# Writing sorted edge keys to memory element by element instead of through a transpose, in a four-layer graph kernel

## The chip, the core and the metric

The kernel runs on one core of a Trainium2 chip. The time is device microseconds of one execution. Before the change three runs gave 2556.15, 2560.03 and 2562.58 us; their median is 2560.03 us.

## The reference

Four graph layers run one after the other over 10,000 nodes with 512 features and 2,500 edges: a two-layer attention convolution, a weighted convolution, an equivariant message layer and an edge MLP, each followed by a residual and a layer norm.

```
x = layernorm(x + gat_twice(x, edge_index))          # h = x @ W1, softmax over the edges of a node, sums by dst
x = layernorm(x + relu(segment_sum((x @ W)[src] * edge_weight, dst)))
x = layernorm(x + painn(x, src, dst, edge_attr_20, edge_weight, edge_attr_4))
x = layernorm(x + segment_sum(relu([x[src], x[dst]] @ W.T + b), src))
```

Every sum over edges is a sum over equal keys (`dst` or `src`), so the kernel sorts the edges by both keys. The edges are padded to 2,560, that is 20 tiles of 128.

## The kernel before, in words

The program is a row of stages with a barrier of all engines between them. Everything that the change touches stands in the first, `dense_and_prep`, which ends near 485 us of the span.

Its main work is `h = x @ W1`. The nodes come in blocks of 256, called macros here, and the loop index `i` stands for two of them (m = 2i and 2i+1). For each macro SyncE (SP) loads `x_in` (L253, 512 KB) into one of two buffers; VectorE splits it into a rounded part and a rest (`splits`, L575 and L577); TensorE multiplies (L420 to L422, three products for each slice; two tiles of 128 nodes for a macro); ScalarE copies the sums out of PSUM (L489, one for a tile); VectorE forms the attention sums (L591); SP stores the rows `h` (L260, two for a macro) and the attention sums `al` (L264, one). Each of these waits for the one ahead of it by semaphore. TensorE needs the rest `x_lo` of a macro before it starts that macro. SP issues in program order from one queue: within a macro it loads macro m+2, then stores macro m. `splits(m)` waits for macro m-2 to have left TensorE and for its load.

Beside it runs the preparation of the edges, written by hand into each engine's order between passes of the loop. GpSimd scatters the edge records by rank into `rec_d` and `rec_s`, reads them back sorted as `srt[0]` and `srt[1]` (128 partitions, 20 tiles, 8 fields; field 0 is the key) and the heads of the tiles, `head`, and later scatters the node order (L380). VectorE works on them from L700.

Three vectors of the sorted keys are wanted in memory by later stages: `row_d` and `row_s` (the keys of each order; place 0 of each tile of 128 is given the key of place 127) and `scan_row`, the keys of the first order as they are. In memory they lie in order of place, in SBUF a tile's 128 places are 128 partitions. So before the change the keys are copied together (`key_col`, L708), turned by TensorE against an identity matrix (L470), copied out of PSUM by VectorE as 20 and 40 rows of 128 keys (L786 to L788), and stored by SP (L300 to L302), after pass 12 of the loop. The transpose stands in TensorE's order after pass 11, right ahead of the two small products (L473, L474) that sum up the counts.

`row_d`, `row_s` and `scan_row` are first read in the second stage (L913, L873).

Of the kernel before, what the change touches and what calls it, by code (L numbers as in the profile page):

```python
# [25 lines left out]
ALU = mybir.AluOpType  # L26
ACT = mybir.ActivationFunctionType

P = 128
# [4 lines left out]
ET = -(-E // P)  # L34
EP = ET * P
# [38 lines left out]
def node_tiles(m):  # L74

    return range(1 if isinstance(m, int) and 2 * m + 1 >= TILES else 2)


def dense_and_prep(nc, sem, x_t, w, avec, h_out, al_out, ends_row, ends_col, ew_col, rec_d, rec_s, scan_row, row_d, row_s,
# [19 lines left out]
    with ExitStack() as ctx:  # L99
        sb = Space(nc, "g1", held.end)  # L100
# [34 lines left out]
        srt = [sb(f"srt{o}", [P, ET, REC]) for o in range(2)]  # L135
        nxt = [sb(f"nxt{o}", [P, ET, REC]) for o in range(2)]
        ends = sb("ends", [1, 2, REC])
        head = sb("head", [1, 2, ET, REC])
        ident = sb("ident", [P, P])
        key_col = sb("key_col", [P, 2, ET])  # L140
        mask_row = sb("mask_row", [2 * ET, P])
        key_row = sb("key_row", [ET, P])
        zero = sb("zero", [P, FREE])
        ones = sb("ones", [P, P])
        r_i = sb("r_i", [P, ET], I32)
# [14 lines left out]
        base = sb("base", [P, 3])  # L160
# [28 lines left out]
        f_ps = [ps(f"f_ps{s}", [P, PER, 4 * F]) for s in range(4)]  # L189
# [18 lines left out]
        const_done = sem("prep_const_done")  # L208
        lower_set = sem("prep_lower_set")
# [5 lines left out]
        headed = [sem(f"prep_headed{o}") for o in range(2)]  # L215
        sorted_in = sem("prep_sorted_in")
        rows_out = sem("prep_rows_out")
        keys_set = sem("prep_keys_set")
        keys_turned = sem("prep_keys_turned")
        keys_out = sem("prep_keys_out")  # L220
        scat_done = sem("prep_scat_done")
        mapped = sem("prep_mapped")
        marked = sem("prep_marked")
# [14 lines left out]
        u_done = sem("filt_u_done")  # L238
        u_stored = sem("filt_u_stored")

        CONST = 9
        by_place = lambda rows: rows.rearrange("(t p) k -> p t k", p=P)
        in_row = lambda row: row.rearrange("(t p) -> p t", p=P)

# [3 lines left out]
        with nc.Block() as block:  # L248

            @block.sync  # L250
            def _(sp):
                def load(m, s):
                    sp.dma_start(x_in[s][:, :, :],  # L253
                                 x_t[:, bass.ds(m * G, G)].rearrange("(c p) n -> p c n", p=P)).then_inc(x_loaded[s], 16)

                def store(m, s):
                    for j in node_tiles(m):
                        sp.wait_ge(evac_done, 2 + 2 * m + j + 1)
                        sp.sem_inc(passed, 1)
                        sp.dma_start(h_out[bass.ds(m * G + j * P, P), :], h_sb[2 * s + j][:, :]).then_inc(h_stored[2 * s + j], 16)  # L260
                    n = len(node_tiles(m))
                    sp.wait_ge(al_done, 32 + 16 * m + 8 * n)
                    sp.sem_inc(passed, 1)
                    sp.dma_start(al_out[bass.ds(m * G, n * P), :].rearrange("(j p) k -> p j k", p=P),  # L264
                                 al_sb[s][:, 0:n, :]).then_inc(al_stored[s], 16)

                def loop(start, stop):
                    with sp.Fori(start, stop) as i:
                        for s in range(2):
                            m = 2 * i + s  # L270

                            sp.wait_ge(lo_done, m + 1)
                            sp.sem_inc(passed, 1)
                            load(m + 2, s)
                            store(m, s)

                load(0, 0)
                for k in range(2):
                    sp.dma_start(w_raw[:, k, :], w[k * P:(k + 1) * P, :]).then_inc(w_in[k], 16)
                load(1, 1)  # L280
                for k in range(2, KC):

                    sp.wait_ge(w_lo_done, k - 1)
                    sp.dma_start(w_raw[:, k % 2, :], w[k * P:(k + 1) * P, :]).then_inc(w_in[k % 2], 16)
                sp.dma_start(a_rows[:, :, :], avec.partition_broadcast(P)).then_inc(a_in, 16)
                def load_w2(k):
                    if k >= 2:

                        sp.wait_ge(w2_lo_done, k - 1)
                    sp.dma_start(w_raw[:, k % 2, :], w2[k * P:(k + 1) * P, :]).then_inc(w2_in[k % 2], 16)  # L290

                loop(0, W2_FROM - 2)
                for g in range(GROUPS):
                    sp.wait_ge(u_done, g + 1)
                    sp.dma_start(u_tab[g * PER * P:(g + 1) * PER * P].rearrange("(t p) k -> p t k", p=P),
                                 u[g][:, :, :]).then_inc(u_stored, 16)

                loop(W2_FROM - 2, W2_FROM)
                sp.wait_ge(keys_out, 3)
                sp.dma_start(row_d.rearrange("(t p) -> t p", p=P), mask_row[0:ET, :]).then_inc(rows_out, 16)  # L300
                sp.dma_start(row_s.rearrange("(t p) -> t p", p=P), mask_row[ET:2 * ET, :]).then_inc(rows_out, 16)
                sp.dma_start(scan_row[1:EP + 1].rearrange("(t p) -> t p", p=P), key_row[:, :]).then_inc(rows_out, 16)  # L302
                for n in range(W2_PASSES):
                    load_w2(2 * n)
                    load_w2(2 * n + 1)
                    loop(W2_FROM + n, W2_FROM + n + 1)
                loop(W2_FROM + W2_PASSES, PASSES - 1)
                for s in range(2):
                    store(MACROS - 2 + s, s)
                for s in range(4):  # L310
                    sp.wait_ge(h_stored[s], 16 * len(range(s, TILES, 4)))
                for s in range(2):
                    sp.wait_ge(al_stored[s], 16 * PASSES)
                sp.wait_ge(u_stored, 16 * GROUPS)
                sp.wait_ge(rows_out, 16 * 3)

            @block.gpsimd
            def _(pool):
# [8 lines left out]
                pool.iota(own_i[:, :], [[1, TILES]], base=0, channel_multiplier=TILES).then_inc(const_done, 1)  # L327
                pool.memset(ones[:, :], 1.0).then_inc(const_done, 1)
                pool.memset(lower[:, :], 1.0).then_inc(lower_set, 1)
                pool.memset(ident[:, :], 0.0).then_inc(lower_set, 1)  # L330
                pool.wait_ge(lower_set, 2)
                pool.affine_select(out=ident[:, :], in_=ident[:, :], compare_op=ALU.not_equal, fill=1.0,
                                   base=0, pattern=[[-1, P]], channel_multiplier=1).then_inc(const_done, 1)

                pool.affine_select(out=lower[:, :], in_=lower[:, :], compare_op=ALU.is_gt, fill=0.0,
                                   base=0, pattern=[[-1, P]], channel_multiplier=1).then_inc(const_done, 1)
# [7 lines left out]
                pool.dma_start(y[:, :, :], attr4_col).then_inc(f_loaded, 16)  # L344
                pool.wait_ge(const_done, CONST)
                pool.wait_ge(v, 1)
# [41 lines left out]
            def _(pe):  # L388
# [74 lines left out]
                for g in range(4, GROUPS):  # L463
                    factors(g)
                loop(RANKED + 5, RANKED + 7)

                pe.wait_ge(keys_set, 2)
                pe.wait_ge(const_done, CONST)
                pe.wait_ge(u_done, 3)
                pe.transpose(f_ps[2][0:2 * ET, 0, 0:P], key_col[:, :, :].rearrange("p o t -> p (o t)"),  # L470
                             ident[:, :]).then_inc(keys_turned, 1)
                pe.wait_ge(kinds_done, 1)
                pe.matmul(f_ps[1][:, 0, 0:4], lower[:, :], count_of[:, :], start=True, stop=False)  # L473
                pe.matmul(f_ps[1][:, 0, 0:4], ones[:, :], first_of[:, :], start=False, stop=True).then_inc(summed_up, 1)  # L474
                loop(RANKED + 7, PASSES - 1)
# [76 lines left out]
            def _(dve):  # L552
# [7 lines left out]
                def settle():  # L560

                    dve.wait_ge(v, steps)
# [64 lines left out]

                dve.wait_ge(const_done, CONST)
                dve.wait_ge(cols_in, 32)
# [74 lines left out]
                for o in range(2):  # L704
                    step(dve.tensor_copy(srt[o][0:1, 1:ET, :], head[:, o, 1:ET, :]))
                settle()
                for o in range(2):
                    dve.tensor_copy(key_col[:, o, :], srt[o][:, :, 0]).then_inc(keys_set, 1)  # L708
                for o in range(2):
                    key = srt[o][:, :, 0]  # L710
                    step(dve.tensor_tensor(is_last[:, o, :], key, nxt[o][:, :, 0], ALU.not_equal))
# [69 lines left out]
                step(dve.tensor_tensor(away[:, 0, :], away[:, 1, :], own[:, :], ALU.subtract))  # L781
                body(RANKED + 6)

                dve.wait_ge(keys_turned, 1)
                turned = f_ps[2][0:2 * ET, 0, :]
                dve.tensor_copy(mask_row[:, 1:P], turned[:, 1:P]).then_inc(keys_out, 1)  # L786
                dve.tensor_copy(mask_row[:, 0:1], turned[:, P - 1:P]).then_inc(keys_out, 1)
                dve.tensor_copy(key_row[:, :], f_ps[2][0:ET, 0, 0:P]).then_inc(keys_out, 1)  # L788
                dve.wait_ge(summed_up, 1)
                step(dve.scalar_tensor_tensor(shift[:, :], f_ps[1][:, 0, 0:3], -1.0, base[:, :], ALU.add, ALU.subtract))  # L790
                step(dve.tensor_copy(n_ends[:, :], f_ps[1][:, 0, 3:4]))
# [2135 lines left out]
def graph_layers(nc, x_t, x, ends_row, ends_col, ew_col, attr20_t, attr4_col, w1, a1, b1, w2, a2, b2, wfc, bfc,  # L2927
# [29 lines left out]
    class Hold:  # L2957
# [9 lines left out]
    held.side = sb("side", [P, ET, TAB])  # L2967
    held.end = sb.end
    stage(dense_and_prep, x_t, w1, a1, h1, al1, ends_row, ends_col, ew_col, rec_d, rec_s, scan_row, row_d, row_s, map_d, map_s,
          perm_tab, slot_tab, attr20_t, pw1, pb1, pw2b, attr4_col, u_tab, w2, held)  # L2970
    stage(node_layers, held, h1, al1, scan_row, row_d, tab_d2, tab_s, map_d, map_s, slot_tab, b1, a2, h2, al2,
# [43 lines left out]
```

## Time and profile before

| | |
|---|---|
| median of three runs | 2560.03 us |
| the profiled execution's own time | 2562.58 us |
| its span, first to last instruction | 2560.6 us |
| TensorE busy | 2336.7 us, 91% |
| VectorE busy | 1621.1 us, 63% |
| mean granted clock of TensorE | 0.949 |

The span is divided into 40 slices of 64 us by the page; the first stage is the first seven and a half. The page's list of costly groups is sorted by busy time and shows the products. An instruction that occurs once or twice, as those of this change do, is found only in the timeline of a short stretch.

### The profile page before, as it was taken

What the parts mean: (1) busy time and instruction counts of PE and PEld (TensorE: products, weight loads), DVE (VectorE), ACT (ScalarE), POOL (GpSimd) and SP (SyncE); (2) the same over time, 40 slices, a digit from 0 to 9 for tenths busy, and PEclk for the clock granted to TensorE, in tenths of its full rate; (3) what the DMA queues carried; (4) which work ended last, traced back from release to release, by engine and by line L of the source; (5) the groups of instructions that cost most, each with busy time, mean ns of one, the idle gap of its engine ahead of it and who ended that gap; (6) DMA issues with size and microseconds to landing.
All of it is one profiled execution on the core that took longest, in us unless ns stands there. A gap on an engine that the chain in (4) does not pass through costs nothing. (4 is left out here: it accounts for less than half of the span.)

```text
span 2560.6 us, 34902 instructions
## 1 busy us (share of the span) xinstructions
PE 2336.7 (91%) x10787; PEld 1875.6 (73%) x10787; DVE 1621.1 (63%) x4787; ACT 1073.9 (42%) x1998; POOL 1038.7 (41%) x999
## 2 busy tenths in 40 slices
PE   6998999699999999999999999999999485883897
PEld 5877888588888888888888878878888353662565
DVE  7767777456668444443566458888888486353665
ACT  5951122123665222222556345555444253452343
POOL 2056376161222667034322125665544452640232
PEclk8999999899999999999999999999999798675898
DMA  5434556433675332222666445665444374443332
GB/s 185 142 134 122 186 177 178 155 94 113 238 253 208 108 97 79 91 95 84 218 242 235 159 161 196 196 205 196 159 161 155 121 235 160 125 138 135 105 98 66
DMA packets 176570, 397.10 MB, mean 155 GB/s; under 512 B 52087, under 2 KB 78494, under 8 KB 175486
## 3 DMA queue, kind: packets, MB, share of 16 engines
q0 software_dynamic: 65424, 184.83, 23.9%
q1 hardware_dynamic: 111002, 210.52, 23.2%
q8 instruction: 70, 1.15, 0.2%
q14 instruction: 74, 0.61, 0.1%
HBM read 224.84 MB, written 170.42 MB: 154 GB/s over the span
## 5 line engine op out<-in xcount | busy, mean ns | idle before, releaser
L1518 PE MATMUL g_h_ps<-held_w_hi,g_x_hi 128*128 128x512 f32 x1264 | 512.6, 406 | 2.5 <-DVE g_x_lo L1642 2.5
L1520 PE MATMUL g_h_ps<-held_w_hi,g_x_lo 128*128 128x512 f32 x1264 | 495.1, 392 | 0.0
L1519 PE MATMUL g_h_ps<-held_w_lo,g_x_hi 128*128 128x512 f32 x1264 | 493.6, 391 | 0.0
L1554 ACT ACTIVATE g_act_t<-g_t_ps,g_b_col 128x256 f32<-128x256 f32 (+1 forms) x640 | 261.8, 468 | 520.9 <-PE g_t_ps L1492 520.9
L1640 DVE CAST g_x_hi<-g_act_t 128x512 fp32r<-128x512 f32 (+1 forms) x320 | 166.1, 519 | 219.4 <-ACT g_act_t L1554 218.9
L591 DVE CUSTOM_DVE_ANT_0 g_prod<-g_h_sb,g_a_rows 128x256 f32<-128x256 f32 x632 | 224.9, 420 | 95.0 <-ACT g_h_sb L489 92.3
L1520 PEld LDWEIGHTS g_h_ps<-held_w_hi,g_x_lo 128*128 128x128 f32 x1264 | 237.6, 188 | 52.4
L1518 PEld LDWEIGHTS g_h_ps<-held_w_hi,g_x_hi 128*128 128x128 f32 x1264 | 238.1, 188 | 46.3 <-DVE g_x_lo L1642 2.9
L1519 PEld LDWEIGHTS g_h_ps<-held_w_lo,g_x_hi 128*128 128x128 f32 x1264 | 238.6, 189 | 43.2
L1518 PE MATMUL g_h_ps<-fc_w_hi,g_x_hi 128*128 128x512 f32 x632 | 264.8, 419 | 2.9 <-DVE fc_w_lo L1734 2.2
L420 PE MATMUL g_h_ps<-g_w_hi,g_x_hi 128*128 128x512 f32 x616 | 242.5, 394 | 22.9 <-DVE g_x_lo L577 22.9
L1520 PE MATMUL g_h_ps<-fc_w_hi,g_x_lo 128*128 128x512 f32 x632 | 251.1, 397 | 0.0
L1519 PE MATMUL g_h_ps<-fc_w_lo,g_x_hi 128*128 128x512 f32 x632 | 250.8, 397 | 0.0
L421 PE MATMUL g_h_ps<-g_w_lo,g_x_hi 128*128 128x512 f32 x616 | 241.2, 392 | 0.0
L422 PE MATMUL g_h_ps<-g_w_hi,g_x_lo 128*128 128x512 f32 x616 | 241.1, 391 | 0.0
L1642 DVE TENSOR_TENSOR g_x_lo<-g_act_t,g_x_hi 128x512 fp32r<-128x512 f32 (+1 forms) x320 | 224.8, 702 | 11.0
L1567 ACT ACTIVATE g_h_sb<-g_h_ps 128x512 f32<-128x512 f32 x158 | 94.7, 599 | 308.5 <-PE g_h_ps L1520 308.4
L1492 PE MATMUL g_t_ps<-g_ident,g_x_in 128*128 128x128 f32 x1264 | 191.4, 274 | 18.5 <-DMA g_x_in<-h,held_perm 18.4
L1492 PEld LDWEIGHTS g_t_ps<-g_ident,g_x_in 128*128 128x128 f32 x1264 | 158.6, 141 | 61.9 <-issue 18.8
L489 ACT ACTIVATE g_h_sb<-g_h_ps 128x1024 f32<-128x1024 f32 x79 | 81.4, 1031 | 276.2 <-PE g_h_ps L422 253.0
L1658 DVE CUSTOM_DVE_ANT_0 g_prod<-g_h_sb,g_a_rows 128x256 f32<-128x256 f32 x320 | 116.7, 419 | 120.8 <-ACT g_h_sb L1567 120.7
L1378 POOL DMA_INDIRECT g_x_in<-h,held_perm x99 | 100.6, 1016 | 173.3 <-PE g_t_ps L1492 124.4
(395 smaller groups left out, 4370.3 us busy)
## 6 DMA issues: line engine op xcount, KB each, us to landing
h<-g_h_sb SPq DMA_DIRECT2D x158, 512.0 KB, 3.1
g_x_in<-h SPq DMA_DIRECT2D x59, 512.0 KB, 4.4
g_x_in<-in_dram SPq DMA_DIRECT2D x40, 512.0 KB
h<-g_rows_own SPq DMA_DIRECT2D x40, 512.0 KB, 4.8
x<-fc_x SPq DMA_DIRECT2D x20, 512.0 KB, 4.5
x<-conv_x SPq DMA_DIRECT2D x20, 512.0 KB, 3.2
x<-painn_normed SPq DMA_DIRECT2D x20, 512.0 KB
g_w_raw<-in_dram SPq DMA_DIRECT2D x12, 512.0 KB, 4.7
```

The lines of the kernel that those rows point to most:

```text
L420: pe.matmul(out, xh, wh, start=(k == 0), stop=False)
L421: pe.matmul(out, xh, wl, start=False, stop=False)
L422: last = pe.matmul(out, xl, wh, start=False, stop=(k == KC - 1))
L591: dve.tensor_tensor_reduce(prod[hd % 2][:, :], h_sb[2 * s + j][:, cols], a_rows[:, a, cols], 1.0, 0.0, ALU.mult, ALU.add, al_sb[s][:, j, a ...
L1492: last = pe.transpose(t_ps[f % 2][:, c, j * P:(j + 1) * P], x_in[s][j][:, k * P:(k + 1) * P], ident[:, :])
L1518: pe.matmul(out, xh, wh, start=(k == 0), stop=False)
L1519: pe.matmul(out, xh, wl, start=False, stop=False)
L1520: last = pe.matmul(out, xl, wh, start=False, stop=(k == KC - 1))
L1554: last = act.activation(act_t[:, k, 0:width], t_ps[f % 2][:, c, 0:width], ACT.Relu, bias=b_col[:, m // GM, k:k + 1])
L1640: dve.tensor_copy(hi, whole).then_inc(hi_done, 1)
L1642: dve.tensor_tensor(lo, whole, hi.bitcast(F32), ALU.subtract).then_inc(lo_done, 1)
L1658: dve.tensor_tensor_reduce(prod[hd % 2][:, :], h_sb[u % 3][:, cols], a_rows[:, a, cols], 1.0, 0.0, ALU.mult, ALU.add, al_sb[i % 3][:, a * ...
```

## The change

The transpose, the five copies around it, the identity matrix and the three stores of full rows go. In their place SP stores the keys straight out of `srt`, with five transfers in which each 4-byte key is a piece of its own: 127 partitions by 20 keys into `row_d` and again into `row_s` (place 0 of each tile is left out), 20 keys for each of them from the records in memory (place 0), and 128 by 20 keys into `scan_row`. They stand after the five stores of `u_tab` and ahead of passes 11 and 12 of the loop, behind a wait for VectorE's signal that `srt` is final.

```diff
@@ sync, after the stores of u_tab @@
+                sp.wait_ge(first_set, 1)
+                for o, (rec_in, row_out) in enumerate(((rec_d, row_d), (rec_s, row_s))):
+                    last_keys = by_place(rec_in[P - 1:P - 1 + EP])[0:1, :, 0:1].rearrange("p t k -> p (t k)")
+                    sp.dma_start(in_row(row_out)[1:P, :], srt[o][1:P, :, 0],
+                                   allow_slow_non_contiguous=True).then_inc(rows_out, 16)
+                    sp.dma_start(in_row(row_out)[0:1, :], last_keys, allow_slow_non_contiguous=True).then_inc(rows_out, 16)
+                sp.dma_start(in_row(scan_row[1:EP + 1]), srt[0][:, :, 0],
+                               allow_slow_non_contiguous=True).then_inc(rows_out, 16)
                 loop(W2_FROM - 2, W2_FROM)
-                sp.wait_ge(keys_out, 3)
-                sp.dma_start(row_d.rearrange("(t p) -> t p", p=P), mask_row[0:ET, :]).then_inc(rows_out, 16)
-                sp.dma_start(row_s.rearrange("(t p) -> t p", p=P), mask_row[ET:2 * ET, :]).then_inc(rows_out, 16)
-                sp.dma_start(scan_row[1:EP + 1].rearrange("(t p) -> t p", p=P), key_row[:, :]).then_inc(rows_out, 16)
@@ gpsimd, start @@
-                pool.memset(ident[:, :], 0.0).then_inc(lower_set, 1)
-                pool.wait_ge(lower_set, 2)
-                pool.affine_select(out=ident[:, :], in_=ident[:, :], compare_op=ALU.not_equal, fill=1.0,
-                                   base=0, pattern=[[-1, P]], channel_multiplier=1).then_inc(const_done, 1)
+                pool.wait_ge(lower_set, 1)
@@ tensor, after pass 11 @@
-                pe.wait_ge(keys_set, 2)
-                pe.wait_ge(const_done, CONST)
-                pe.wait_ge(u_done, 3)
-                pe.transpose(f_ps[2][0:2 * ET, 0, 0:P], key_col[:, :, :].rearrange("p o t -> p (o t)"),
-                             ident[:, :]).then_inc(keys_turned, 1)
                 pe.wait_ge(kinds_done, 1)
+                pe.wait_ge(u_done, 2)
@@ vector @@
-                for o in range(2):
-                    dve.tensor_copy(key_col[:, o, :], srt[o][:, :, 0]).then_inc(keys_set, 1)
+                dve.sem_inc(first_set, 1)
...
-                dve.wait_ge(keys_turned, 1)
-                turned = f_ps[2][0:2 * ET, 0, :]
-                dve.tensor_copy(mask_row[:, 1:P], turned[:, 1:P]).then_inc(keys_out, 1)
-                dve.tensor_copy(mask_row[:, 0:1], turned[:, P - 1:P]).then_inc(keys_out, 1)
-                dve.tensor_copy(key_row[:, :], f_ps[2][0:ET, 0, 0:P]).then_inc(keys_out, 1)
```

SP's order before the change, from the stores of `u_tab` (its buffers carry the names `g_early_row` and `g_early_signs`) to the first load of pass 11:

```order
L295 DMA u_tab<-g_early_row_72 128x4x256 x2
L295 DMA u_tab<-g_early_row_73 128x4x256 x2
L295 DMA u_tab<-g_early_signs_74 128x4x256
L268 UNCONDITIONAL_BRANCH
L268 ISA
L253 ISA
L253 DMA g_x_in_58<-in_dram 128x4x256
```

And after the change (`g_srt_94` is `srt[0]`, `g_srt_95` is `srt[1]`):

```order
L289 DMA u_tab<-g_early_row_73 128x4x256 x2
L289 DMA u_tab<-g_early_signs_74 128x4x256
L294 DMA row_d<-g_srt_94 127x20x1
L296 DMA row_d<-rec_d 20x1
L294 DMA row_s<-g_srt_95 127x20x1
L296 DMA row_s<-rec_s 20x1
L297 DMA scan_row<-g_srt_94 128x20x1
L262 UNCONDITIONAL_BRANCH
L262 ISA
L247 ISA
L247 DMA g_x_in_58<-in_dram 128x4x256
```

Five transfers now stand ahead of the load of `x_in` and of every load and store that follows it. The three that they replace stood behind pass 12.

SP's order before the change at the place where those three were, between pass 12 and pass 13 (`g_w_raw` holds two slices of the second layer's weights):

```order
L264 DMA al<-g_al_sb_69 128x2x8
L268 REGISTER_ALU
L268 COMPARE_AND_BRANCH
L300 DMA row_d<-g_mask_row 20x128
L301 DMA row_s<-g_mask_row 20x128
L302 DMA scan_row<-g_key_row 20x128
L290 DMA g_w_raw<-in_dram 128x1024 x2
```

After the change nothing stands there between the last store of `al` and the loads of `g_w_raw`.

## Rows read from the trace of the kernel before

**Rows 1.** The page: busy time of each engine over the span.
```profile
PE 2336.7 (91%) x10787; PEld 1875.6 (73%) x10787; DVE 1621.1 (63%) x4787; ACT 1073.9 (42%) x1998; POOL 1038.7 (41%) x999
```
**Rows 2.** A window around the change's place; the first row names the columns.
```profile
core 0: us, PE busy (x) PEld busy (x) DVE busy (x) ACT busy (x) POOL busy (x), PEclk, DMA share, GB/s
280.00:320.00 40.00, 40.00 (x180) 33.10 (x180) 32.06 (x156) 7.19 (x7) 2.71 (x5) 1.00 0.66 216
```
**Rows 3.** Timeline of SP's issues (start us, us, what), 294 to 308 us.
```profile
294.36 3.36 SPq L295 DMA_DIRECT2D u_tab<-g_early_row  x4
297.77 1.31 SPq L295 DMA_DIRECT2D u_tab<-g_early_signs  x1
299.50 1.00 SPq L253 DMA_DIRECT2D g_x_in<-in_dram  x1
300.85 1.75 SPq L260 DMA_DIRECT2D h<-g_h_sb  x2
...
305.78 0.59 SPq L253 DMA_DIRECT2D g_x_in<-in_dram  x1
```
**Rows 4.** Timeline of ScalarE and VectorE: macro 22 leaves TensorE, macros 24 and 25 are split.
```profile
300.50 1.03 ACT L489 ACTIVATE g_h_sb<-g_h_ps 128x1024 f32<-128x1024 f32 x1 [4.34 <-PE g_h_ps L422]
...
305.86 0.69 DVE L575 CAST g_x_hi<-g_x_in 128x1024 fp32r<-128x1024 f32 x1 [1.45 <-PE g_h_ps L422]
306.59 1.23 DVE L577 TENSOR_TENSOR g_x_lo<-g_x_in,g_x_hi 128x1024 fp32r<-128x1024 f32 x1
315.20 0.28 DVE L786 COPY g_mask_row<-g_f_ps 40x127 f32<-40x127 f32 x1
...
315.67 0.14 DVE L790 SCALAR_TENSOR_TENSOR g_shift<-g_f_ps,g_base 128x3 f32<-128x3 f32 x1
...
319.47 0.69 DVE L575 CAST g_x_hi<-g_x_in 128x1024 fp32r<-128x1024 f32 x1 [0.28 <-DVE g_perm L814]
```
**Rows 5.** Timeline of TensorE between macro 23 and macro 24.
```profile
311.10 0.27 PE L470 MATMUL g_f_ps<-g_ident,g_key_col 128*40 128x128 f32 x1
311.20 0.28 PE L473 MATMUL g_f_ps<-g_count_of,g_lower 128*128 128x4 f32 x2
...
311.57 0.48 PE L420 MATMUL g_h_ps<-g_w_hi,g_x_hi 128*128 128x512 f32 x1
```
**Rows 6.** View by tile of `tab_d`: a load in 32-byte pieces, and its landing.
```profile
L1887 SPq DMA_DIRECT2D conv_tabs<-tab_d x1: 370/370/370, 2026.1 to 2026.1; - x1
...
DMA to landing us min/median/max: 3.3/3.3/3.3
```
**Rows 7.** View by line of L264: stores in 32-byte pieces, and their landing.
```profile
L264 SPq DMA_DIRECT2D al<-g_al_sb x40: 332/383/387, 41.2 to 484.6; - x40
...
DMA to landing us min/median/max: 1.4/1.6/4.0
```
**Rows 8.** Timeline of TensorE behind a wait for VectorE.
```profile
231.95 0.79 PE L420 MATMUL g_h_ps<-g_w_hi,g_x_hi 128*128 128x512 f32 x1 [7.61 <-DVE g_x_lo L577]
232.54 0.63 PE L421 MATMUL g_h_ps<-g_w_lo,g_x_hi 128*128 128x512 f32 x1
...
235.40 0.40 PE L422 MATMUL g_h_ps<-g_w_hi,g_x_lo 128*128 128x512 f32 x1
235.63 0.40 PE L420 MATMUL g_h_ps<-g_w_hi,g_x_hi 128*128 128x512 f32 x1
```
**Rows 9.** Windows of that wait and behind it, columns as in rows 2.
```profile
224.00:232.00 8.00, 0.39 (x3) 0.06 (x1) 7.60 (x43) 1.02 (x1) 4.50 (x5) 0.78 0.17 66
232.00:236.00 4.00, 4.00 (x11) 3.18 (x12) 4.00 (x25) 0.00 (x0) 3.08 (x4) 0.60 0.02 0
```
**Rows 10.** Timeline of VectorE at the copies of the keys.
```profile
223.03 0.27 DVE L708 COPY g_key_col<-g_srt 128x20 f32<-128x20 f32 x2
223.21 0.19 DVE L711 TENSOR_TENSOR g_is_last<-g_srt,g_nxt 128x20 f32<-128x20 f32 x1
```
**Rows 11.** Timeline of GpSimd at the end of the stage.
```profile
487.46 0.20 POOL L1352 MEMSET g_ident<- 128x128 f32 x1 [45.83 <-POOLq L2953]
```

More of the change, by code:

```diff
@@ L138, in dense_and_prep @@
         head = sb("head", [1, 2, ET, REC])
[L139 to L142, printed above, removed]
         zero = sb("zero", [P, FREE])
@@ L217, in dense_and_prep @@
         rows_out = sem("prep_rows_out")
-        keys_set = sem("prep_keys_set")
-        keys_turned = sem("prep_keys_turned")
-        keys_out = sem("prep_keys_out")
+        first_set = sem("prep_first_set")
         scat_done = sem("prep_scat_done")
@@ L239, in dense_and_prep @@
         u_stored = sem("filt_u_stored")
-        CONST = 9
+        CONST = 8
         by_place = lambda rows: rows.rearrange("(t p) k -> p t k", p=P)
@@ L314, in _ @@
                 sp.wait_ge(u_stored, 16 * GROUPS)
-                sp.wait_ge(rows_out, 16 * 3)
+                sp.wait_ge(rows_out, 16 * 5)
             @block.gpsimd
```

## The prediction

> **What bounds the kernel now.** I read the page first: TensorE is busy for 2336.7 of 2560.6 us, VectorE for 1621.1 [rows 1]. A share over the span says nothing of one stage, so I then read the window around the places that the change touches: from 280 to 320 us TensorE is busy for 40.00 of 40 us, at the full clock, and VectorE for 32.06 [rows 2]. The stage is bound by TensorE. What the change removes from VectorE and GpSimd is worth nothing there by itself; what delays TensorE costs its full length, since a barrier ends the stage and nothing later catches up. So the question is who feeds TensorE, and how close to late it is.
>
> That is the timeline of three engines. SP issues four stores of `u_tab`, a fifth, and only then the load of `x_in` for macro 24, at 299.50 [rows 3]. VectorE begins to split it at 305.86, after a wait of 1.45 us [rows 4]. The view puts the wait down to TensorE, but this split waits for two things: macro 22 off TensorE, which it was by 300.50, when ScalarE began to copy its last tile [rows 4], and the load. So it was the load, landed at about 305.8: 6.3 us after its issue, behind 2.5 MB of `u_tab`. The rest `x_lo` is ready at 306.59 + 1.23 = 307.82; TensorE starts macro 24 at 311.57 without a wait [rows 4, 5]. **The load of macro 24 has 311.57 - 307.82 = 3.75 us to spare.** It is just ahead of this load that the change puts its five transfers.
>
> **What the change removes.** On TensorE the transpose: the next product starts 311.20 - 311.10 = 0.10 us after it [rows 5]. On VectorE the two copies of the keys, 223.21 - 223.03 = 0.18 us [rows 10]; these lie in the one chain of VectorE that TensorE waits 7.61 us for, until 231.95 [rows 8], so they count in full. The three copies at L786, 315.67 - 315.20 = 0.47 us [rows 4], lie beside busy TensorE: 0, and they help what is said of the next split below. GpSimd's identity matrix goes; GpSimd does nothing here that TensorE waits for: 0. The three stores behind pass 12 go; nothing waits for their landing before the next stage: 0. The gain is 0.3 us, and the bounds on it, with all copies counted in full, are 0 and 0.8.
>
> **What it adds.** The wait for `first_set` is no wait: VectorE passes that point near 223 us [rows 10], SP reaches it after 299 [rows 3]. The transfers are another matter. Each piece is one key of 4 bytes, since neighbours in memory lie in different partitions. That makes 127 x 20 = 2540 pieces for `row_d`, the same for `row_s`, twice 20 for their first places, and 2560 for `scan_row`.
>
> The price of a piece. The trace has no 4-byte store of SP. The nearest rows are 32-byte pieces of the same queue: `conv_tabs` is 128 partitions by 20 places, 2560 pieces, 160 on each of 16 DMA engines, and lands after 3.3 us [rows 6]; a store of `al` is 256 pieces, 16 on each, and lands after 1.6 us [rows 7]. The difference is (3.3 - 1.6) / (160 - 16) = 11.8 ns a piece and engine. For bounds: from below, if the load's fixed part is not the store's 1.6 us but 2.0, my estimate of how far they can differ, (3.3 - 2.0) / 160 = 8 ns. From above, a `u_tab` store of 512 pieces of 1 KB holds SP for 1.31 us [rows 3], 32 pieces an engine, 41 ns a piece of 256 times the size. I take 11.8 ns, the row nearest in kind and count.
>
> How many engines share the pieces decides more. The transfers of rows 6 and 7 have 128 partitions, 8 for each engine. 127 is a prime: it can't be dealt out in equal shares to any number of engines but one (or 127). I take it that the two 127-row transfers run on one engine each, the same one, and that `scan_row` with its 128 rows is spread. No row here shows a transfer of 127 rows, so this is the step with the most risk. The Trainium skill speaks against the change at this point: its page "DMA: Bandwidth & Descriptors", in the section "Why a DMA increments its semaphore by 16 and not by 1", has a DMA use the largest number of engines up to 16 that divides the slowest dimension on both sides, and names 127 partitions as a case that gets one engine, on SP's path the lowest-numbered. No run here shows the rule yet. By it the sum stands as below; without it the transfers would be the 5.7 us of the first rival.
>
> On the one engine then: 2540 + 2540 + 160 of `scan_row` + 4 of the short ones = 5244 pieces, x 11.8 ns = **61.9 us**. The load of macro 24 has a sixteenth of its pieces on that engine, in the same queue behind them, and its semaphore counts only when all sixteen shares have landed. It lands 61.9 us later, at about 367.7. Whether SP itself is held in its issues or not doesn't matter to this sum: the stores of `h` and the load of macro 25 are behind in the same queue and need some 5 us afterwards, against 11 us of products (48 at 0.23 us [rows 8]) that TensorE then has.
>
> TensorE's wait: 61.9 - 3.75 = 58.1 us. Behind it the clock: after the wait of 7.61 us the products took 0.63 us instead of 0.40, at a granted clock of 0.60 over the window (part at 1.2, part at 2.4 GHz) [rows 8, 9]. Eight products stood between 231.95 and 235.40, 3.45 us, where 8 x 0.23 = 1.84 is usual: 1.6 us. I take the same here, with 0 and 4 as bounds since the wait is longer.
>
> What is late next: the split of macro 25. It began 319.47 - 307.82 = 11.65 us after the split of 24 had ended [rows 4], and takes 2 us more, while TensorE needs it 11 us after starting macro 24, 12.6 with the slow clock. In those 11.65 us are waits for ScalarE that fall away when its copies are long done, and the 0.47 us of removed copies. I count 0, at most 1. GpSimd, which scatters the node order behind VectorE's signal, moves by the same 58 us as the rest and has 45.83 us of idle time at the end of the stage [rows 11]: covered.
>
> **The sum.** 58.1 + 1.6 - 0.3 = +59.4 us, on the profiled execution's own 2562.6 (2560.6 of span and 2.0 around it): 2622.0. That execution lies 2.55 us above the median of 2560.03, so against the median the forecast is **2619 us**.
>
> **The rivals.**
> - *The pieces are spread over all engines.* Then 7660 / 16 = 480 pieces x 11.8 ns = 5.7 us; 3.75 of it is to spare, so +1.9 - 0.3 = +1.6 us: 2562, not slower. The point from which it decides: below 3.75 us of delay, 318 pieces on the busiest engine, nothing is lost. For it: all small transfers in rows 6 and 7 are fast. Against it: all of these have 128 rows.
> - *Each of the two runs on an engine of its own.* 2540 + 160 + 4 = 2704 pieces, 31.9 us; 31.9 - 3.75 + 1.6 - 0.3 = +29.5: 2589. For it: nothing forces the same engine. Against it: nothing tells them apart either, since the two transfers have the same shape.
> - *A 4-byte store costs far more than a 32-byte load.* At twice the price, 23.6 ns, 123.8 us: 123.8 - 3.75 + 1.3 = +121: 2681; at 41 ns, 215 us: +213, 2773. For it: memory is written here in pieces 512 bytes apart, while the row that I price by is a load. Against it: a landing of 1.6 us for stores of 256 small pieces leaves little room for a high price [rows 7]. The Trainium skill, "DMA: Bandwidth & Descriptors", "Specifications", says that below 512 B a transfer is read, changed and written back; the 32-byte stores of `al` were under that size too and were quick.
> - *The removed work was on the path after all.* 0.8 us at most: 2559. With the transfers somehow hidden this would be no change.
>
> **How the numbers follow.** One engine at 8 to 17 ns: 0.60. Slower pieces on one engine: 0.19. Two engines: 0.07. Spread: 0.12. Faster by something I don't see: 0.02. A measurement of this kernel can tell 0.3%, about 8 us, from no change; so slower 0.86, same 0.12, faster 0.02. The likeliest case's own range is 8 ns (42.0 - 3.75 + 1.3 = +39.5, 2600) to 17 ns (89.1 us, +86.7, 2647). To hold 8 in 10 the range goes down to the two-engine case, 2589, and up to about 27 ns a piece, 141.6 - 3.75 + 1.3 = +139, 2699. I say 2589 to 2700.
>
> **What would show it.** Right: the timeline of TensorE has one new wait for `x_lo`, of 50 to 65 us, that begins near 311 us; the split of macro 24 starts near 368 and the view names the load or TensorE ahead of it; the share of DMA in that stretch is about a sixteenth, as only one engine works; the granted clock is at its lower level at the end of it; SP's issues behind the five are held or its next wait is long; the stages behind it are moved as a whole, with the same lengths. The first step is wrong if the wait is under 3 us (spread) or near 28 (two engines); the price is wrong if the share of DMA is a sixteenth but the wait is far from 58. The forecast as a whole is wrong if no wait stands behind 311 us, or if a later stage changes its length.

## The result, and the profile after

Four runs after the change gave a median of 2628.99 us (2627.36 to 2629.91), four of the kernel before a median of 2561.31 us. The ratio is 1.0267, with a 95% interval of 1.0245 to 1.0289: the change made the kernel slower by 67.7 us. The forecast was +59.4 us, 2619 us, with a range from 2589 to 2700.

The profiled execution took 2635.33 us, 72.8 more than the one of before. The page of the changed kernel; its first line of engines answers to [rows 1]:

```profile
span 2633.2 us, 34895 instructions
PE 2335.7 (89%) x10786; PEld 1874.6 (71%) x10786; DVE 1619.6 (62%) x4782; ACT 1073.2 (41%) x1998; POOL 1040.7 (40%) x997
DMA packets 184198, 397.10 MB, mean 151 GB/s; under 512 B 59775, under 2 KB 86122, under 8 KB 183114
```

No engine is busy for longer, and the bytes moved are the same 397.10 MB. The packets under 512 B went from 52,087 to 59,775. The added 7,688 are, but for 28, the 7,660 pieces of the five stores. A page like this says that something waits, not where. The waits of TensorE between 240 and 480 us, where the kernel before has none:

```profile
PE g_h_ps L415 <- DVE g_x_lo L568: 67.2, 1, 67.2
```

One wait, of 67.2 us. The timeline of SP's issues over the same place, which answers to [rows 3]:

```profile
300.91 1.31 SPq L289 DMA_DIRECT2D u_tab<-g_early_signs  x1
302.26 1.26 SPq L294 DMA_DIRECT2D row_d<-g_srt  x1
303.57 30.39 SPq L296 DMA_DIRECT2D row_d<-rec_d  x1
334.00 0.40 SPq L294 DMA_DIRECT2D row_s<-g_srt  x1
334.45 29.41 SPq L296 DMA_DIRECT2D row_s<-rec_s  x1
363.90 0.49 SPq L297 DMA_DIRECT2D scan_row<-g_srt  x1
364.83 0.96 SPq L247 DMA_DIRECT2D g_x_in<-in_dram  x1
```

The second column is how long the issuing instruction was held. The store of 2,540 pieces is let through at once (1.26 us); the next instruction, a store of only 20 keys, is held for 30.39 us until the queue has taken the pieces ahead of it. Whoever reads only the row with the long time would blame the wrong transfer. In the kernels below the same store of 20 keys is held for under 2 us where the rows ahead of it are cut otherwise, and a load in its place is held for 30 us. The load of macro 24 is issued at 364.83.

The timeline of VectorE and TensorE where the wait ends, from the changed kernel, which answers to [rows 4, 5]:

```profile
379.82 0.69 DVE L566 CAST g_x_hi<-g_x_in 128x1024 fp32r<-128x1024 f32 x1 [72.27 <-DMA g_x_in<-in_dram]
...
381.90 0.79 PE L415 MATMUL g_h_ps<-g_w_hi,g_x_hi 128*128 128x512 f32 x1 [67.17 <-DVE g_x_lo L568]
...
385.03 0.39 PE L416 MATMUL g_h_ps<-g_w_lo,g_x_hi 128*128 128x512 f32 x1
```

The view names the load as what VectorE waited for. Two windows within the wait (columns as in [rows 2], the last two being the DMA share and GB/s):

```profile
320.00:330.00 10.00, 0.00 (x0) 0.00 (x0) 0.00 (x0) 0.00 (x0) 0.00 (x0) 0.50 0.12 0
...
370.00:376.00 6.00, 0.00 (x0) 0.00 (x0) 0.00 (x0) 0.00 (x0) 0.00 (x0) 0.50 0.91 57
```

All five engines stand still from 320 to 330 us, TensorE's clock is at its lower level, 1.2 GHz, and the DMA engines read 0.12 busy while moving nothing that counts (0 GB/s). From 370 to 376, with `scan_row` and the load in the queue, they are 0.91 busy at 57 GB/s; in the window of [rows 2] it was 0.66 for 216 GB/s. That second stretch is where the forecast was too short.

Where the 72.8 us are: between the last `u_tab` store and the load's issue there were 299.50 - 297.77 = 1.7 us before [rows 3] and 364.83 - 300.91 = 63.9 after, so 62.2 more. From the load's issue to its split there were 305.86 - 299.50 = 6.4 us before [rows 3, 4] and 379.82 - 364.83 = 15.0 after, so 8.6 more. 62.2 + 8.6 - 3.75 to spare = 67.1 against a measured wait of 67.2. The clock behind the wait: seven products between 381.90 and 385.03 took 3.1 instead of 1.6 us, 1.5 more. Another 3.1 us had arisen before this place: the `u_tab` stores began at 297.50 instead of 294.36, from a longer wait at the start of the stage (16.97 instead of 13.05 us, up to 39 us). It belongs to this execution and not to the change: a kernel below with the same program up to there (`scan_late`) has 12.33 us for that wait and starts these stores at 294.89. The rest, 1 us, is spread over the later stages.

### The profile page after: what moved, and what is told of

It reads as the page before. It is cut to its first block and busy times, and to the rows that moved or that the text cites. A ratio compares the mean times of both kernels' runs of the same rounds, so it can differ in the third digit from the quotient of the medians.

```text
span 2633.2 us, 34895 instructions
## 1 busy us (share of the span) xinstructions
PE 2335.7 (89%) x10786; PEld 1874.6 (71%) x10786; DVE 1619.6 (62%) x4782; ACT 1073.2 (41%) x1998; POOL 1040.7 (40%) x997
## 2 busy tenths in 40 slices
DMA packets 184198, 397.10 MB, mean 151 GB/s; under 512 B 59775, under 2 KB 86122, under 8 KB 183114
## 5 line engine op out<-in xcount | busy, mean ns | idle before, releaser
L1477 PE MATMUL g_t_ps<-g_ident,g_x_in 128*128 128x128 f32 x1264 | 191.8, 274 | 18.6 <-DMA g_x_in<-h,held_perm 18.4
L415 PEld LDWEIGHTS g_h_ps<-g_w_hi,g_x_hi 128*128 128x128 f32 x616 | 116.9, 190 | 122.0 <-issue 80.3
```

What stands on the lines that cost most here:

```text
L415: pe.matmul(out, xh, wh, start=(k == 0), stop=False)
L1477: last = pe.transpose(t_ps[f % 2][:, c, j * P:(j + 1) * P], x_in[s][j][:, k * P:(k + 1) * P], ident[:, :])
```

## The experiments

Two of these kernels were timed over several runs, which is said with them. The others were run once. Their whole times are not compared, since the kernel before alone gave 2555.8 to 2570.4 us over the day; what is read from them is single waits and holds in their traces.

**Cut the 127 rows into 112 and 15; all seven stores then issued by GpSimd instead of SP; cut into 122 and 5; scan_row alone moved.** The diff shows 112 and 15; for 122 and 5 the limit is 123. Two theories for the 67 us: the pieces of a 127-row transfer all go through one DMA engine, or a 4-byte store costs 11.8 ns in memory whoever sends it.

```diff
-                    sp.dma_start(in_row(row_out)[1:P, :], srt[o][1:P, :, 0],
-                                   allow_slow_non_contiguous=True).then_inc(rows_out, 16)
+                    for a, b in ((1, 113), (113, P)):
+                        sp.dma_start(in_row(row_out)[a:b, :], srt[o][a:b, :, 0],
+                                     allow_slow_non_contiguous=True).then_inc(rows_out, 16)
```

> The changed kernel with each 127-row store cut into one of 112 rows and one of 15. One-engine theory: the pieces are now spread (140 and 20 an engine for each key vector, 160 of scan_row: 484 on the busiest engine, 5.7 us at 11.8 ns), so SP's issues are held for about 6 us instead of 61 and TensorE's wait of 67.2 us shrinks to about 2 us, 2561 us in all. Add-on (slow memory): the load behind scan_row took 15.0 us from issue to split instead of 6.4; if memory takes spread 4-byte stores in at that pace (8.6 + 1.9 us for 2560 of them, 4.1 ns each), 7660 of them cost 31 us and the wait is about 27 us, 2587 us. Memory-only theory (11.8 ns for each 4-byte store whatever engine sends it): nothing changes, wait 67 us, 2629 us.

Measured: 2591.3 us (four runs; seven of the kernel before 2562.3), ratio 1.0106, interval 1.0081 to 1.0131. TensorE's wait is 23.2 us. SP's timeline of this kernel:

```profile
299.73 4.83 SPq L295 DMA_DIRECT2D row_d<-g_srt  x2
304.60 0.82 SPq L297 DMA_DIRECT2D row_d<-rec_d  x1
305.47 4.09 SPq L295 DMA_DIRECT2D row_s<-g_srt  x2
```

30 us of hold became 5. The same bytes, the same pieces, the same addresses: only the number of rows in an instruction differs. The memory-only theory falls. But 23.2 us remain where the price by engine alone gives 2. With a slow intake of spread 4-byte stores, 27 us had been expected. The kernel is still 29 us slower than the kernel before.

> The changed kernel with each 127-row store cut into 122 rows (2 x 61) and 5 rows. One-engine theory, if the number of engines is one that divides the rows: 122 rows go over 2 engines, 1220 pieces each, and 5 rows over 5, 20 pieces each: 1240 on the busiest engine, 14.6 us a key vector instead of 30. Each long hold of SP shrinks from 30 to about 15 us and TensorE's wait from 67.2 to about 36 us. A theory that any row count other than a multiple of 16 goes to one engine: 2440 + 100 pieces, 30 us, no change. Memory-only theory: no change.

Measured: the two stores and what follows are held for 16.27 and 13.66 us, about half of 30, and TensorE waits 38.1 us. The window from 320 to 330 us of this kernel and, for comparison, of the changed kernel in the section above, differ in the last but one column, the DMA share (and by 1 GB/s):

```profile
320.00:330.00 10.00, 0.00 (x0) 0.00 (x0) 0.00 (x0) 0.00 (x0) 0.00 (x0) 0.50 0.23 1
```

0.23 against 0.12: twice as many engines at work, in half the time. 122 is 2 x 61, so I read it as two engines against one; the last run below settles that 127 rows have one. The theory that every count which is no multiple of 16 goes to one engine falls as well.

> The changed kernel with only the store of scan_row (128 rows) moved behind pass 12. If the 8.6 us by which the load of macro 24 took longer than before come from scan_row's 2560 spread stores, the load is split about 6.4 us after its issue again, and TensorE's wait is 67.2 - 8.6 = 58 to 59 us; a new wait of up to 10 us less its slack may stand behind pass 12. If they come from the two 127-row stores, the wait stays near 66 us.

Measured, in the timelines of this kernel:

```profile
361.69 0.42 SPq L247 DMA_DIRECT2D g_x_in<-in_dram  x1
...
366.09 0.69 DVE L565 CAST g_x_hi<-g_x_in 128x1024 fp32r<-128x1024 f32 x1 [61.15 <-DMA g_x_in<-in_dram]
...
368.18 0.79 PE L414 MATMUL g_h_ps<-g_w_hi,g_x_hi 128*128 128x512 f32 x1 [56.04 <-DVE g_x_lo L567]
```

The load is split 4.4 us after its issue instead of 15.0 (6.4 was expected), and TensorE waits 56.04 us instead of 67.17 (58 to 59 was expected). So `scan_row`, the transfer that is spread over all the engines, cost 11.1 us. It did not go away by the move: a new wait of 8.2 us stands behind pass 12, and the second stage begins only 1.7 us earlier than in the changed kernel (558.14 and 559.85, GpSimd's IOTA).

> As cut_112 (112 and 15 rows), but all seven stores are issued by GpSimd between its loads of the marks and its wait for the slots, where it was idle for 31.8 us in the kernel before. If SP's queue order is what hurts, the load of macro 24 is no longer behind them: no new wait of TensorE, 2560 us, at best 0.3 us under the kernel before. If memory is slow to take the spread 4-byte stores in, the loads and stores beside them are slowed all the same: a wait of up to 27 us.

Measured: 2584.5 us, ratio 1.0092, interval 1.0064 to 1.012. GpSimd issues the seven stores between 289.7 and 295.8 us, and SP, which has none of them in its queue, is held all the same:

```profile
294.93 7.08 SPq L289 DMA_DIRECT2D u_tab<-g_early_row  x4
302.05 13.85 SPq L289 DMA_DIRECT2D u_tab<-g_early_signs  x1
```

In [rows 3] the same two issues took 3.36 and 1.31 us. TensorE waits 17.9 us, against 23.2 with SP issuing. Another queue helps little, so most of the delay arises behind the queues, where both meet: in the DMA engines or in memory, which this run doesn't tell apart. The page of this run counts only 290 more packets under 512 B than that of the kernel before, where SP's seven stores gave 7,748 more; on GpSimd's queue a packet of the page is not a piece.

**One transfer at a time, added to the kernel before.** To price each shape by itself, the kernel before got one more store by SP, into scratch memory that nothing reads, between the `u_tab` stores and the load of macro 24. Each statement behind the wait is a kernel of its own; `extra` is the scratch table of 2560 records of 32 bytes, and `extra_out` a semaphore that SP waits for at the end of the stage.

```diff
+                sp.wait_ge(keys_set, 2)
+                sp.dma_start(in_row(extra.rearrange("a b -> (a b)")[0:EP]), srt[0][:, :, 0],
+                             allow_slow_non_contiguous=True).then_inc(extra_out, 16)
...
+                sp.dma_start(by_place(extra), srt[0][:, :, :]).then_inc(extra_out, 16)
...
+                sp.dma_start(by_place(extra)[1:P, :, :], srt[0][1:P, :, :]).then_inc(extra_out, 16)
```

> The kernel before with one more store of SP in that place: 127 rows x 20 pieces of 32 bytes into a scratch table, 2540 pieces. One-engine theory with a price for a piece, not for a byte: the next SP issues are held for about 30 us, TensorE's wait is 30.0 - 3.75 = 26 us. If the 11.8 ns were the price of a 4-byte store in memory, the 32-byte pieces go faster: hold well under 30 us.

> The kernel before with one more store of SP in that place: 128 rows x 20 pieces of 32 bytes into a scratch table, pieces of neighbouring rows side by side in memory. If the slow memory comes from 4-byte pieces 512 bytes apart, 32-byte pieces are taken in at the engines' pace: 1.9 us, no wait. If any 2560 small stores do it: a wait near 7 us as in the run with 4 bytes.

> The kernel before, with one more store of SP in the place where the change put its five: 128 rows x 20 keys of 4 bytes into a scratch vector, as scan_row is stored in the changed kernel, after all. Price by engine alone: 160 pieces, 1.9 us, inside the 3.75 us to spare: no wait at macro 24. Slow memory: as behind scan_row in the changed kernel, load delayed by 8.6 + 1.9 = 10.5 us, wait of 6.8 us.

The timeline with 127 rows of 32 bytes, SP's issue of the load of macro 24 and its split:

```profile
302.33 29.97 SPq L255 DMA_DIRECT2D g_x_in<-in_dram  x1
335.79 0.69 DVE L580 CAST g_x_hi<-g_x_in 128x1024 fp32r<-128x1024 f32 x1 [29.88 <-DMA g_x_in<-in_dram]
```

The split with 128 rows of 32 bytes:

```profile
308.63 0.70 DVE L580 CAST g_x_hi<-g_x_in 128x1024 fp32r<-128x1024 f32 x1 [3.72 <-DMA g_x_in<-in_dram]
```

And with 128 rows of 4 bytes:

```profile
320.44 0.69 DVE L581 CAST g_x_hi<-g_x_in 128x1024 fp32r<-128x1024 f32 x1 [13.15 <-DMA g_x_in<-in_dram]
```

127 rows of 32-byte pieces hold the load for 29.97 us, as 127 rows of 4-byte pieces held theirs for 30.39 and 29.41: on one engine the price is of a piece, 11.6 to 12.0 ns, not of a byte. TensorE's wait is 24.7 us where 26 was expected. The Trainium skill, "DMA: Bandwidth & Descriptors", in "Why small descriptors are slow (HBM only)", names an overhead of a fixed number of cycles for each packet and a fixed amount of descriptor metadata for each DMA operation; the equal holds agree with a cost that doesn't grow with the bytes. Spread over 16 engines, 32-byte pieces cost little: the load is split 308.63 - 301.42 = 7.2 us after its issue, against 6.4, and TensorE does not wait. The same number of 4-byte pieces makes it 320.44 - 303.80 = 16.6 us and a wait of 7.9, where 6.8 was expected with slow memory. So there is a second price, which the first theory lacks.

**Is it the size of the piece?** Two more stores of the same place and kind, with the same 2560 pieces of 4 bytes, and only their addresses changed.

```diff
+                sp.dma_start(by_place(extra)[:, :, 0:1], srt[0][:, :, 0:1],
+                             allow_slow_non_contiguous=True).then_inc(extra_out, 16)
...
+                sp.dma_start(extra.rearrange("a b -> (a b)")[0:EP].rearrange("(p t) -> p t", p=P), srt[0][:, :, 0],
+                             allow_slow_non_contiguous=True).then_inc(extra_out, 16)
```

> The kernel before with one more store of SP in the same place: 128 rows x 20 keys of 4 bytes, each written 32 bytes from its neighbour (field 0 of the scratch table's records), 2560 pieces. With 4-byte pieces side by side the load of macro 24 took 16.6 us from issue to split, with 32-byte pieces 7.2 us, in the kernel before 6.4 us. If a piece of 4 bytes is slow in memory by its size alone, this one takes 16 us as well. If it is slow because many pieces fall into one short stretch of memory (16 neighbours within 64 bytes), only two share one here and it takes 7 to 9 us.

> The kernel before with one more store of SP in the same place: 128 rows x 20 keys of 4 bytes, each row's 20 keys side by side in memory (80 bytes a row), 2560 pieces. If size alone makes them slow: 16 us from issue to split of macro 24. If it is pieces of one short stretch of memory sent by different rows and at different moments: here neighbours come from the same row one behind the other, and it takes 7 to 9 us; if neighbours close in time are what hurts, it takes 16 us or more.

The timeline of the first, SP's issue of the load and its split:

```profile
304.46 2.87 SPq L255 DMA_DIRECT2D g_x_in<-in_dram  x1
...
313.71 0.69 DVE L581 CAST g_x_hi<-g_x_in 128x1024 fp32r<-128x1024 f32 x1 [5.75 <-DMA g_x_in<-in_dram]
```

And of the second:

```profile
301.22 2.85 SPq L255 DMA_DIRECT2D g_x_in<-in_dram  x1
...
324.66 0.69 DVE L581 CAST g_x_hi<-g_x_in 128x1024 fp32r<-128x1024 f32 x1 [19.98 <-DMA g_x_in<-in_dram]
```

The load of macro 24, from issue to split, behind 2560 small pieces on 16 engines:

| the pieces | us | more than without | TensorE's wait |
|---|---|---|---|
| none (kernel before) | 6.4 | | none |
| 32 bytes, side by side | 7.2 | 0.8 | none |
| 4 bytes, 32 bytes apart | 9.3 | 2.9 | 0.5 |
| 4 bytes, neighbours from neighbouring rows (as `scan_row`) | 16.6 | 10.2 | 7.9 |
| 4 bytes, neighbours from the same row | 23.4 | 17.0 | 14.8 |

In all four kernels the added store also moves the load's issue by 1.4 us: it comes 3.2 us after the start of the last `u_tab` store, against 1.7. So the load is late by 2.2, 4.3, 11.6 and 18.4 us; less the 3.75 us to spare, the last three give waits of 0.55, 7.9 and 14.7 us, against 0.5, 7.9 and 14.8 measured.

With their first bytes in the same places, 4-byte pieces cost 2.1 us more than 32-byte pieces. The larger part comes from where the pieces fall, since the last three rows have the same count, size, source and number of rows and differ only in the addresses written. Side by side is slower than apart, and slower still where the neighbours come from one row. For the last case the two guesses on record pointed to opposite sides; the one that "neighbours close in time are what hurts" held. That it is time, and not which engine sends the neighbours, isn't shown, as no view here gives the order of the pieces. Whether memory itself or the path to it is slow, and how, no run here shows; "slow memory" stands below for whatever lies behind the engines.

**The five stores in the old place.** The block of five moved behind pass 12, nothing else changed.

> The changed kernel with all five stores moved behind pass 12, where the three stores were before the change. The sum is the same but the load of macro 28 has more to spare there: issued at 340.62, landed some 4.6 us later, needed for a product that starts near 355.1 after a split of 2 us: 353.1 - 345.2 = 7.9 us instead of 3.75. TensorE's wait: 67.2 + 3.75 - 7.9 = 63 us, and no wait at macro 24. If the wait were set by the stores' place behind the five u_tab stores rather than by their own pieces, it would be far shorter.

Measured: no wait at macro 24, and one of 66.3 us behind pass 12; 63 was expected. The place among the stores of `u_tab` is not the cause. With the 7.9 us to spare that the later place was reckoned to have, the load was late by 66.3 + 7.9 = 74.2 us, instead of 67.2 + 3.75 = 71.0. The two loads of the second layer's weights, which stand between the five and the load of `x_in`, are held too (4.78 us instead of 0.85), and their 1 MB lies ahead of it.

**One engine or two?** The DMA share of 0.12 is two sixteenths; one engine with two pieces under way and two engines at half the pace look alike. Large pieces tell them apart. Here `extra` is a scratch table of 128 rows of 4096 bytes, and `a_rows` a table in SBUF that was loaded long before.

```diff
+                sp.wait_ge(a_in, 16)
+                sp.dma_start(extra[1:P, :], a_rows[1:P, 0, :]).then_inc(extra_out, 16)
```

> The kernel before with one more store of SP in the same place: 127 rows of 4096 bytes, one piece a row, 520 KB, into a scratch table. It settles whether a 127-row transfer has one engine or two: with 2540 small pieces the DMA share read 0.12, two of sixteen, at 11.8 ns a piece, which one engine with two pieces under way at a time and two engines at 23.6 ns would both give. Large pieces keep an engine busy by their bytes: a u_tab store of 524 KB on sixteen engines held SP for 1.31 us, 32.8 KB an engine. One engine: 520 / 32.8 x 1.31 = 20.8 us of hold or late landing, share near 0.06 in that stretch beside the other traffic, TensorE's wait about 20.8 - 3.75 = 17 us. Two engines: 10.4 us, share 0.12, wait about 6.6 us. All sixteen: 1.3 us, no wait.

Measured, in the timeline of this kernel, SP's issue of the load of macro 24 and its split:

```profile
302.75 10.15 SPq L255 DMA_DIRECT2D g_x_in<-in_dram  x1
...
327.86 0.69 DVE L580 CAST g_x_hi<-g_x_in 128x1024 fp32r<-128x1024 f32 x1 [21.50 <-DMA g_x_in<-in_dram]
```

And a window of it while the store runs (the last two columns are the DMA share and GB/s):

```profile
308.00:314.00 6.00, 5.65 (x28) 4.58 (x27) 0.00 (x0) 1.59 (x2) 0.00 (x0) 1.00 0.09 33
```

TensorE waits 16.3 us (17 for one engine, 6.6 for two), at a share of 0.09 and 33 GB/s, where a single engine's part of a `u_tab` store is 32.8 KB in 1.31 us, 25 GB/s, and two would be 50. So 127 rows go to one engine. A share of 0.12 from one engine then means, as I read it, that about two small pieces are under way on it at a time. A window of the kernel with the neighbours from the same row shows that the share is no plain busy time where pieces are small, since it goes above 1:

```profile
316.00:322.00 6.00, 0.00 (x0) 0.00 (x0) 0.00 (x0) 0.00 (x0) 0.00 (x0) 0.50 1.27 75
```

## Why the forecast came out as it did

**The slack.** Right. 3.75 us to spare; with it the sum 62.2 + 8.6 - 3.75 meets the measured wait within 0.1 us, and the three waits in the table above give the same figure within 0.1 us. The added store of 127 rows gives it again: VectorE waited 29.88 us for the load, 28.4 more than before, and TensorE 24.7, which is 3.7 less than that.

**One engine for 127 rows.** Right, and this was the step with the most risk. The rule of the Trainium skill on which engines a transfer gets ("DMA: Bandwidth & Descriptors", "Why a DMA increments its semaphore by 16 and not by 1") agrees with the holds: 30 us for 127 rows and about 15 for 122. For 112 and 15 rows they are 4 to 5 us, short as by the rule, but above the 1.9 us that 160 pieces an engine would take at 11.8 ns. The rivals with spread pieces and with an engine for each of the two stores are both out; the two holds, 30.39 and 29.41 us, came one after the other and did not overlap.

**The price of a piece.** Right for this engine: 11.8 ns against 11.6 to 12.0. It was worked out from a load of 32-byte pieces on sixteen engines and from landings given to a tenth of a microsecond, with bounds of 8 and 41 ns, and held for 4-byte stores on one engine. That it met the price within 2% was luck; that it was near was not. The two stores of 127 rows with the short ones were priced at 5084 x 11.8 ns = 60.0 us, and with `scan_row` moved away the measured delay is 56.0 + 3.75 = 59.8 us.

**`scan_row`.** Here the sum failed. It was priced as 160 pieces an engine at 11.8 ns, 1.9 us. It cost 11.1 us, as moving it alone shows (67.17 to 56.04), nearly all of it not in SP's hold but in the load behind it, 15.0 instead of 4.4 us. The price of a piece on one engine does not hold for small pieces that sixteen engines write side by side. The rival that a 4-byte store costs far more had a part of this, but put it on the single engine, where it isn't: there 4-byte and 32-byte pieces took the same time. The forecast wait was 58.1 us and the measured one 67.2, 9.1 more, and this term is short by 9.2. That the medians differ by 67.7 and so are 8.3 above the forecast fits too, but less sharply: the interval of the ratio spans 62.8 to 74.0 us.

**The clock and the removed work.** 1.5 us against 1.6. The 0.3 us of gain is too small for the whole time, but the part for the two copies can be read: from the first instruction of VectorE's chain (`head`) to the product that waits for it are 231.95 - 222.51 = 9.44 us in the kernel before, and 9.44 to 9.46 in the six kernels above that keep the copies; in the changed kernel and the five built on it they are 9.37 to 9.39. So the copies were worth 0.07 us and not 0.18. The wait itself, 7.45 us where it was 7.61 [rows 8], doesn't show this, since it varies by more between kernels that agree in this place.

**What is late next.** Nothing: the split of macro 25 begins at 391.04, 9.3 us after that of 24 has ended, and TensorE does not wait for it. It is the low clock that hides it, by little: the next split is ready 391.77 + 1.23 - 381.90 = 11.1 us after TensorE starts macro 24, against 10.9 us of products at the full clock and 12.4 as they ran. In the kernel with the 4-byte pieces apart, where TensorE waited only 0.54 us and its clock stayed at the full 2.4 GHz, it waits 0.50 us more for macro 25. GpSimd has 45.16 us of idle time at the end of the stage, where it was 45.83 [rows 11].

**The signs to look for.** The DMA share was to be about a sixteenth and reads 0.12. Since 127 rows go to one engine, as the last run shows, its share counts double here. The wait, 67.2 us, was just outside the 50 to 65 that were given, and the split of macro 24 came at 379.82 where 368 was given, 3.1 us of it from the start of the stage.

## What to carry to other kernels

Before a transfer with a row count such as 127 is put into a queue that feeds the busiest engine, cut its rows into counts that spread: 127 rows took one engine and 30 us for 10 KB, 112 and 15 rows took 5. Count its pieces as well as its bytes, and look at the instruction behind it for the time, since that is where the queue's hold shows. Spread pieces of 4 bytes that lie side by side in memory delayed the transfers behind them here, also those of another queue, so that no variant that writes single keys came within 20 us of the kernel before. The transpose that they were to save cost TensorE 0.1 us [rows 5], and the three stores of full rows made nothing wait.

## What the hardware did that was not expected

The 2560 pieces of 4 bytes delayed a load by 2.9, 10.2 or 17.0 us, depending only on their addresses, at the same count, size and number of rows. And the 7,660 pieces delayed SP's transfers as well when GpSimd had issued them: the stores of `u_tab` were held for 20.9 instead of 4.7 us.
